# Decoder block on one core: first norm applied to a turned copy of x, keys' rotation summed on GpSimd

## The chip, the cores and the metric

One core of a Trainium2 chip runs the kernel. The metric is device time in microseconds, the median over several executions; smaller is better. Times inside an execution are read from one profiled execution and counted from the start of its span.

## What is computed

A decoder block in fp32 on x of 32 sequences x 112 tokens x 256 channels, with a context of 32 x 375 x 256:

```
x = x + self_attn(layernorm(x))             # 16 small head maps, rotary, causal softmax
x = x + cross_attn(ctx, ctx, layernorm(x))  # one head of width 256, 375 context tokens
x = x + moe(layernorm(x))                   # 8 experts 256x256, top 1 by softmax router
_rope: r1 = x1*cos - x2*sin;  r2 = x1*sin + x2*cos
_layernorm: (x - mean) / sqrt(var + 1e-5)
```

## The kernel before

The 32 sequences are taken two at a time (G = 2, 112 tokens each), so there are 16 pairs, p = 0 to 15. A prologue starts pair 0 and a part of pair 1; then steps s = 0 to 13 each do cross-attention of pair s, the softmax and output of self-attention of pair s + 1, the first norm and projections of pair s + 2, and the routing of pairs s - 1 and s - 2. A step before last (s = 14) and a last step (s = 15) have less to do, and 35 tiles of 128 routed rows go through the experts at the end. Steps 0, 1, 12 and 13 are written out, steps 2 to 11 are a loop of two steps per turn.

Every engine has its own queue, written out by hand in order, and engines wait for each other by counting semaphores. What matters here:

- TensorE (PE). `first_transposes` (L360) turns h1, the normed x of pair s + 2, to put channels on partitions; `first_product` (L369) makes queries (n = 0) and keys (n = 1); `first_v` (L381) the values; `first_scores` (L391), `first_probs_T` (L398) and `first_y` (L405) are the self-attention. `cross_queries` (L425), `cross_scores` (L437), `cross_probs_T` (L444, transposes of the exponentials xp), `cross_z` (L454) and `cross_out` (L472) are the cross-attention, `cross_transposes` (L414) turns h2.
- y and the first half of z use the same bank, so `cross_z(p)` waits for x1 of the next pair:

```
def cross_z(p, slot):
    wait(pe, d_x1, p + 2)
```

- ScalarE (ACT) applies the norms (L686, scale and bias from POOL), takes results out of PSUM (L693), and does the exponentials of self-attention (L737) and cross-attention (L768).
- VectorE (DVE) takes minima (L923, L948), statistics of the norms (L874, L882), `first_residual` (L937, forms x1 from y and x), `cross_residual` (L960), the multiplications of the rotation in `rotate` (L907 and L909, from PSUM with cos and sin from SBUF), and the sum of the rotated keys kr (`rotated_part`, L288).
- GpSimd (POOL) turns variances into reciprocal roots in `powers` (L1288 to L1293), sums the rotated queries qr (L288), adds a bias in `with_bias` (L1305) and scatters the routed rows (L1321).
- SyncE (SP) issues the loads: context (`load_ctx`, L303, waits for z of the pair before), x (`load_x`, L298), in step 0 also the experts' weights wexp and biases bexp (L319, L320).

## Time and profile before

| what | value |
|---|---|
| median of 3 runs | 316.39 us (315.57 to 316.48) |
| profiled execution, own time | 316.54 us |
| its span | 314.7 us |
| mean granted clock of TensorE | 0.978 |
| PE busy | 292.0 us (93%) |
| DVE busy | 229.2 us (73%) |
| POOL busy | 185.1 us (59%) |
| ACT busy | 181.6 us (58%) |
| PE's share of the chain that ended last | 83% |

Busy times of different engines overlap. The own time lies 1.8 us above the span because it has the start and the end around it. The chain that ended last is followed back from the last instruction, at each step to what released it. What an engine's busy time is worth depends on whether another engine waits for it at that place.

### The profile page before, as it was taken

Reading aid. Unit: us, or ns where it says so; the run is one execution under the profiler, and the core shown is the slowest. Engines: PE = TensorE matmul, PEld = TensorE weight load, DVE = VectorE, ACT = ScalarE, POOL = GpSimd, SP = SyncE. Lnnn points to the kernel's source line nnn. Section 1 sums busy time; section 2 is a strip of 40 time slices with the busy share of each in tenths; the row PEclk is TensorE's granted clock in tenths of the full one; section 3 lists DMA queues with packets and bytes.
Section 4 is the critical chain, followed back from the end, with each engine's and each line's share of the span. In section 5 each row is a group of like instructions: output and inputs, shape, how many; then the busy total and the mean of one; then the engine's idle time right before and its main releaser. Section 6 shows DMA issues by size and latency. Waiting matters only on the chain.

```text
span 314.7 us, 7204 instructions
## 1 busy us (share of the span) xinstructions
PE 292.0 (93%) x1850; PEld 253.3 (80%) x1850; DVE 229.2 (73%) x850; ACT 181.6 (58%) x577; POOL 185.1 (59%) x351
## 2 busy tenths in 40 slices
PE   8998999999999999999999999999999999699910
PEld 8886989898989898898989898989887687478810
DVE  2573778787878788888878797878886767857630
ACT  2536566657575665666666647566557557267700
POOL 2422354566657575755756665747575665777772
PEclk9999999999999999999999999999999999979985
DMA  7854494443526252525344352615173061487220
GB/s 249 308 178 189 130 424 129 178 133 140 184 88 222 57 204 59 198 59 198 82 174 122 149 167 104 216 62 209 33 209 139 27 200 40 132 280 243 84 85 13
DMA packets 16279, 47.96 MB, mean 152 GB/s; under 512 B 2711, under 2 KB 11015, under 8 KB 13952
## 3 DMA queue, kind: packets, MB, share of 16 engines
q1 hardware_dynamic: 12464, 38.19, 35.8%
q0 software_dynamic: 3504, 8.96, 8.2%
q10 hardware_dynamic: 288, 0.54, 0.5%
q8 instruction: 9, 0.15, 0.2%
q14 instruction: 14, 0.11, 0.1%
HBM read 38.73 MB, written 9.38 MB: 153 GB/s over the span
## 4 chain that ended last, share of the span: by engine, by line
PE 83%; DMA 4%; issue 4%; POOL 2%; ACT 2%; DVE 2%; POOLq 1%; SPq 0%; DVEq 0%; ACTq 0%
PE bank L437 12%; PE bank L454 12%; PE bank L472 9%; PE bank L425 8%; PE bank L369 7%; PE bank L381 5%; PE bank L391 4%; PE bank L405 4%; PE bank L550 4%; PE bank L444 3%; PE bank L360 2%; PE bank L625 2%; DMA out<-eo,eid 2%; PE bank L414 2%; POOL out L1336 2%
## 5 line engine op out<-in xcount | busy, mean ns | idle before, releaser
L1288 POOL TENSOR_SCALAR ve<-mv 112x2 f32<-112x2 f32 x48 | 10.8, 226 | 73.6 <-DVE mv L882 73.6
L1321 POOL DMA_INDIRECT routed_rows<-rowx,pos x32 | 31.9, 998 | 20.8 <-issue 17.7
L437 PE MATMUL bank<-cx,qt 128*112 128x375 f32 x128 | 43.1, 479 | 0.0
L1336 POOL DMA_INDIRECT out<-eo,eid x35 | 35.6, 1018 | 12.0 <-issue 7.1
L454 PEld LDWEIGHTS bank<-xpT,cx 128*128 128x128 f32 x336 | 39.7, 192 | 0.0
L454 PE MATMUL bank<-xpT,cx 128*128 128x112 f32 x336 | 39.6, 274 | 0.0
L550 PE MATMUL bank<-wexp,ehT 128*128 x140 | 37.1, 392 | 0.3 <-ACT ehT L729 0.3
L437 PEld LDWEIGHTS bank<-cx,qt 128*112 128x112 f32 x128 | 21.3, 177 | 13.4 <-ACT qt L775 0.2
L472 PE MATMUL bank<-wvo,zT 128*112 128x264 f32 x128 | 31.3, 386 | 0.0
L369 PE MATMUL bank<-h1T,wself 128*128 128x224 f32 x128 | 29.4, 355 | 0.3 <-ACT h1T L693 0.3
L775 ACT ACTIVATE qt<-bank,bqk 128x224 f32<-128x224 f32 x32 | 14.3, 448 | 26.1 <-PE bank L425 26.1
L425 PE MATMUL bank<-h2T,wqk 128*128 128x224 f32 x128 | 26.9, 353 | 0.9 <-ACT h2T L693 0.9
L550 PEld LDWEIGHTS bank<-wexp,ehT 128*128 128x128 f32 x140 | 25.0, 198 | 2.9 <-issue 0.6
L425 PEld LDWEIGHTS bank<-h2T,wqk 128*128 128x128 f32 x128 | 24.1, 190 | 2.4 <-issue 1.1
L288 POOL TENSOR_TENSOR qr<-tq 128x224 f32<-128x224 f32 x32 | 22.5, 724 | 5.8 <-DVE tq L909 5.8
L693 ACT ACTIVATE zT<-bank 128x224 f32<-128x224 f32 x32 | 11.1, 348 | 25.3 <-PE bank L454 23.0
L1305 POOL TENSOR_TENSOR x1b<-x,bvo 112x264 f32<-112x264 f32 x32 | 25.5, 813 | 0.0
L472 PEld LDWEIGHTS bank<-wvo,zT 128*112 128x112 f32 x128 | 21.4, 177 | 4.5
L1291 POOL TENSOR_TENSOR rs<-ve,mhalf 112x2 f32<-112x2 f32 x32 | 22.9, 715 | 2.7
L369 PEld LDWEIGHTS bank<-h1T,wself 128*128 128x128 f32 x128 | 23.0, 190 | 1.5 <-issue 0.4
L722 ACT ACTIVATE eh<-er_rows 128x256 f32<-128x256 f32 x35 | 20.6, 592 | 5.3 <-DMA er_rows<-routed_rows 5.3
L288 DVE TENSOR_TENSOR kr<-tk 128x224 f32<-128x224 f32 x32 | 22.4, 739 | 0.6
(146 smaller groups left out, 699.2 us busy)
## 6 DMA issues: line engine op xcount, KB each, us to landing
cx<-in_ctxs SPq DMA_DIRECT2D x16, 1518.0 KB, 6.4
er_rows<-routed_rows SPq DMA_DIRECT2D x35, 130.0 KB, 2.8
xs<-in_x SPq DMA_DIRECT2D x16, 224.0 KB, 2.7
wexp<-in_w_expert SPq DMA_DIRECT2D x1, 2048.0 KB, 8.6
routed_rows<-padt POOLq DMA_DIRECT2D x2, 520.0 KB, 5.3
bexp<-in_b_expert SPq DMA_DIRECT2D x1, 1024.0 KB, 10.6
wfold<-in_w_fold SPq DMA_DIRECT2D x1, 768.0 KB, 6.7
out<-eo,eid POOLq DMA_INDIRECT x35, 2.6
```

Source lines behind the costliest of these rows:

```text
L288: a = eng.tensor_tensor(dst[:, c].rearrange("p g t -> p (g t)"), t[:, 0, c], t[:, 1, 1 - c], ALU.add)
L369: m = pe.matmul(ps[:, c], wself[:, n, c], h1T[:, c].rearrange("p g t -> p (g t)"), start=True, stop=True)
L425: m = pe.matmul(ps_qt[c].rearrange("p g t -> p (g t)"), wqk[:, n, c * P:(c + 1) * P], h2T[:, n].rearrange("p g t -> p (g t)"), start=(n == ...
L437: m = pe.matmul(ps_xs[g], qt[:, c, g], cx[:, slot, g, NAT + c * S:NAT + (c + 1) * S], start=(c == 1), stop=(c == 0))
L454: m = pe.matmul(ps_z(p)[c][:, g], cx[:, slot, g, n * D + c * P:n * D + (c + 1) * P], xpT[:, g, n], start=(n == 0), stop=(n == ST - 1))
L472: m = pe.matmul(ps_o[g], zT[:, c, g], wvo[:, c], start=(c == 0), stop=(c == HALF - 1))
L550: m = pe.matmul(ps_tile[k][:, D:2 * D], ehT[:, k, c], wexp[:, bass.ds(starts[j] + c * D, D)], start=(c == 0), stop=(c == HALF - 1))
L722: act.activation(eh[:, k], er_rows[:, held, 0:D], ACT.Identity, bias=er_rows[:, held, C_SHIFT:C_SHIFT + 1], scale=er_rows[:, held, C_RSTD: ...
L1291: pool.tensor_tensor(rs[n, slot][:, :], ve[n][:, :], mhalf[0:T, :], ALU.pow).then_inc(g_pow[n], 1)
L1305: a = pool.tensor_tensor(x1b[:, slot, g], x1[:, slot, g], bvo[:, :], ALU.add)
L1321: pool.indirect_dma_start(out=scratch, out_offset=bass.IndirectOffsetOnAxis(ap=pos[:, slot, g:g + 1].bitcast(U32), axis=0), in_=row[:, slo ...
L1336: pool.indirect_dma_start(out=out_rows, out_offset=bass.IndirectOffsetOnAxis(ap=eid[:, k:k + 1], axis=0), in_=eo[:, k], in_offset=None, bo ...
```

## The change

For pairs 4 to 15 the normed x is no longer made with tokens on partitions and then transposed by PE. The host gives a second, turned copy of x (`x_turned`, channels on partitions). The scale and shift of each token are written from POOL's result to a row in DRAM (`row_norms`), read back spread to all 128 partitions (`norms`), and DVE applies them to the turned copy in two operations (`normed_turned`). A third copy of x (`xn`) is loaded earlier for the statistics, which are now taken five pairs ahead, the powers four pairs ahead. Pairs 0 to 3 are made as before. The sum for the keys, kr, moves from DVE to POOL. On PE, from step 2, the first product goes ahead of y, and `cross_transposes` between the halves of `cross_out`; ACT evacuates both halves of z before the norm of h2. The first and last lines below are cut to the core:

```diff
+            def load_stats_x(p, slot):
+                sp.dma_start(xn[:, slot], x_rows[bass.ds(p * GT, GT), :]...).then_inc(l_xn[slot], 16)
+            def load_turned_x(p, slot):
+                wait(sp, d_h1T, p - 5)
+                sp.dma_start(xT[:, slot]..., x_turned[bass.ds(p * P, P), :]).then_inc(l_xT[slot], 16)
+            def store_norms(p, slot):
+                sp.wait_ge(g_rs[0], p + 1)
+                sp.dma_start(row_norms[slot:slot + 1, :]..., rsnm[:, slot]).then_inc(s_norms[slot], 16)
+            def spread_norms(slot, stored):
+                sp.wait_ge(s_norms[slot], stored)
+                sp.dma_start(norms[:, slot]..., row_norms[slot:slot + 1, :].to_broadcast([P, 2 * GT])
+                             ).then_inc(l_norms[slot], 16)
...
 SP          def step(s, k, half):
+                load_ctx(s + 1, 1 - k)
+                if live(s + 4):
+                    load_turned_x(s + 4, k)
+                if live(s + 5):
+                    load_stats_x(s + 5, 1 - k)
+                if live(s + 3) and turned_pair:
+                    spread_norms(1 - k, (half + k) * 16)
                 if live(s + 3):
                     load_x(s + 3, 1 - k)
+                if live(s + 4):
+                    store_norms(s + 4, k)
                 if isinstance(s, int) and s == 0:
                     sp.dma_start(wexp[:, :], w_expert).then_inc(l_wexp, 16)
...
 PE                 first_probs_T(s + 1)
-                if live(s + 2):
+                if isinstance(s, int) and s < 2:
                     first_transposes(s + 2)
-                cross_probs_T(s, 0)
-                first_y(s + 1)
-                if live(s + 2):
+                    cross_probs_T(s, 0)
+                    first_y(s + 1)
                     first_product(s + 2, 0)
+                else:
+                    cross_probs_T(s, 0)
+                    first_product(s + 2, 0)
+                    first_y(s + 1)
                 cross_probs_T(s, 1)
...
                 cross_z(s, k)
+                first_v(s + 2)
+                cross_out(s, (0,))
                 cross_transposes(s + 1)
-                cross_out(s)
+                cross_out(s, (1,))
...
+            def normed_turned(p, slot, loaded):
+                dve.wait_ge(l_norms[slot], loaded)
+                dve.wait_ge(l_xT[slot], loaded)
+                dve.tensor_tensor(xT[:, slot], xT[:, slot],
+                                  norms[:, slot, 0:1].to_broadcast([P, HALF, GT]), ALU.mult).then_inc(d_scaledT, 1)
+                dve.wait_ge(d_scaledT, p - 3)
+                wait(dve, pe_v, p)
+                dve.tensor_tensor(h1T.rearrange("p c g t -> p c (g t)"), xT[:, slot],
+                                  norms[:, slot, 1:2].to_broadcast([P, HALF, GT]), ALU.add).then_inc(d_h1T, 1)
...
 DVE                route_key(s - 1)
-                first_residual(s + 1, 1 - k)
+                rotate(s + 2, 0)
+                first_residual(s + 1, 1 - k, (half + k + 1) * 16)
                 cross_sum(s)
                 cross_norm(s + 1, 1 - k)
                 norm_means(s + 1, 1)
+                rotate(s + 2, 1)
+                if live(s + 3) and not (isinstance(s, int) and s == 0):
+                    normed_turned(s + 3, 1 - k, (half + k) * 16)
+                if live(s - 1):
+                    route_scale(s - 1, 1 - k)
+                if live(s + 5):
+                    first_norm(s + 5, 1 - k, (half + 2) * 16)
+                    norm_means(s + 5, 0)
-                    rotated_keys(s + 2)
...
 POOL        def step(s, k, half):
-                if live(s + 2):
-                    powers(s + 2, 0, k)
+                if not isinstance(s, int) or s >= 2:
+                    pool.wait_ge(d_h1T, s - 1)
+                with_bias(s, k)
                 if live(s - 1):
                     powers(s - 1, 2, 1 - k)
                 if live(s - 2):
                     row_ids(s - 2, k, 16 + (half - 1) * 16 * G)
                     scatter(s - 2, k)
+                rotated(s + 2)
                 powers(s + 1, 1, 1 - k)
-                with_bias(s, k)
-                if live(s + 2):
-                    rotated(s + 2)
+                rotated_keys(s + 2)
+                if live(s + 4):
+                    powers(s + 4, 0, k, half * 16)
```

In step 13 the tables of the early tiles (`early_tiles`, `first_rows_of_tiles`, `tile_tables`) move behind all of this on DVE. A looped step is written out twice more at the end (steps 10 and 11), so the loop covers steps 2 to 9.

PE's queue in a looped step, from the first transposes of xp to the first matmul of z, before; in brackets are the semaphores waited for:

```order
L360 MATMUL bank<-cst,h 128x112 [waits a_qt,a_h1]
L360 MATMUL bank<-cst,h 128x112 x3
L444 MATMUL bank<-cst,xp 128x112 [waits a_xp]
L444 MATMUL bank<-cst,xp 128x112 x2
L405 MATMUL bank<-v,p1T 112x264 [waits a_pT,a_v]
L405 MATMUL bank<-v,p1T 112x264
L369 MATMUL bank<-h1T,wself 128x224 [waits d_tq,a_h1T]
L369 MATMUL bank<-h1T,wself 128x224
L444 MATMUL bank<-cst,xp 128x112 [waits a_xp]
L444 MATMUL bank<-cst,xp 128x112 x2
L369 MATMUL bank<-h1T,wself 128x224 [waits d_tk,a_h1T]
L454 MATMUL bank<-xpT,cx 128x112 [waits a_xpT,d_x1]
```

The same stretch after the change (L494 is cross_probs_T, L419 first_product, L455 first_y, L504 cross_z):

```order
L494 MATMUL bank<-cst,xp 128x112 [waits a_xp]
L494 MATMUL bank<-cst,xp 128x112 x2
L419 MATMUL bank<-h1T,wself 128x224 [waits d_tq,d_h1T]
L419 MATMUL bank<-h1T,wself 128x224
L455 MATMUL bank<-v,p1T 112x264 [waits a_pT,a_v]
L455 MATMUL bank<-v,p1T 112x264
L494 MATMUL bank<-cst,xp 128x112 [waits a_xp]
L494 MATMUL bank<-cst,xp 128x112 x2
L419 MATMUL bank<-h1T,wself 128x224 [waits d_tk,d_h1T]
L419 MATMUL bank<-h1T,wself 128x224
L504 MATMUL bank<-xpT,cx 128x112 [waits a_xpT,d_x1]
```

The four transposes of h1 are gone, and the product of the queries stands ahead of y; z's wait for d_x1 is the same.

DVE's queue in a looped step, from the end of the routing key to the statistics of x, before (L937 is first_residual, L907 and L909 the rotation):

```order
L948 TENSOR_REDUCE mnx<-bank 112x1 [waits a_xp]
L996 TENSOR_TENSOR oh<-cst,idx 112x16 [waits pe_rank,d_idx]
L937 SCALAR_TENSOR_TENSOR x<-bank,ri,xs 112x264 [waits g_x1b,a_h2,pe_y,d_ri1]
L952 RECIPROCAL rix<-sumx 112x2 [waits a_xp]
L874 BN_STATS st<-x 112x6 [waits d_x1]
L882 BN_AGGR mv<-st 112x2 [waits d_st1,g_ve1]
L907 TENSOR_TENSOR tq<-bank,cst 128x448 [waits g_q,pe_q]
L909 TENSOR_TENSOR tq<-bank,cst 128x448
L907 TENSOR_TENSOR tk<-bank,cst 128x448 [waits d_kr,pe_k]
L288 TENSOR_TENSOR kr<-tk 128x224 [waits pe_s,d_tk]
L1017 RECIPROCAL rowx<-sr 112x2 [waits a_er]
```

and after (L974 and L976 are the rotation, L1005 first_residual, L949 and L953 normed_turned):

```order
L1064 TENSOR_TENSOR oh<-cst,idx 112x16 [waits pe_rank,d_idx]
L974 TENSOR_TENSOR tq<-bank,cst 128x448 [waits g_q,pe_q]
L976 TENSOR_TENSOR tq<-bank,cst 128x448
L1005 SCALAR_TENSOR_TENSOR x<-bank,ri,xs 112x264 [waits g_x1b,pe_y,a_h2,d_ri1,l_x1]
L1005 SCALAR_TENSOR_TENSOR x<-bank,ri,xs 112x264
L1020 RECIPROCAL rix<-sumx 112x2 [waits a_xp]
L926 BN_STATS st<-x 112x6 [waits d_x1]
L934 BN_AGGR mv<-st 112x2 [waits d_st1,g_ve1]
L974 TENSOR_TENSOR tk<-bank,cst 128x448 [waits kr_made,pe_k]
L949 TENSOR_TENSOR xT<-xT,norms 128x448 [waits l_xT1,l_norms1]
L953 TENSOR_TENSOR h1T<-xT,norms 128x448 [waits pe_v,d_scaledT]
L1085 RECIPROCAL rowx<-sr 112x2 [waits a_er]
```

The rotation of the queries now stands ahead of first_residual, that of the keys behind the statistics; the sum for kr is gone, and two operations on the turned copy stand in its place.

SP's queue in steps 0 and 1 after the change. Before, the rows of xT, xn, row_norms and norms aren't there, and wexp follows the load of xs:

```order
L343 DMA cx<-in_ctxs 128x3036
L327 DMA xT<-in_x_turned 128x448
L322 DMA xn<-in_x 112x2x256 [waits d_st0]
L316 DMA xs<-in_x 112x2x256 [waits d_x1]
L333 DMA row_norms<-rsnm 112x4x1 [waits g_rs0]
L367 DMA wexp<-in_w_expert 128x4096
L368 DMA bexp<-in_b_expert 128x2048
L343 DMA cx<-in_ctxs 128x3036 [waits pe_z]
L338 DMA norms<-row_norms 128x448 [waits s_norms0]
```

The large loads of step 0 now stand behind the first store of norms, and the first spread of norms behind those loads.

## Rows read from the trace of the kernel before

**Rows 1.** The page, busy time of each engine.
```profile
PE 292.0 (93%) x1850; PEld 253.3 (80%) x1850; DVE 229.2 (73%) x850; ACT 181.6 (58%) x577; POOL 185.1 (59%) x351
```
**Rows 2.** Windows, steps 10 and 11: span, busy PE, PEld, DVE, ACT, POOL, clock, DMA, GB/s.
```profile
173.20:187.83 14.63, 14.63 (x99) 12.83 (x98) 12.22 (x44) 9.15 (x31) 9.21 (x19) 1.00 0.41 140
187.83:202.46 14.63, 14.63 (x99) 12.84 (x98) 12.03 (x44) 9.26 (x31) 9.16 (x19) 1.00 0.42 138
```
**Rows 3.** Chain of waits in step 10: start us, us, what (L360: transposes of h1).
```profile
178.62 0.48 PE bank L360 x4
179.10 0.29 PE bank L444 x3
```
**Rows 4.** Timeline of weight loads, steps 10 and 11: start us, us, engine, line, operation.
```profile
175.65 2.17 PEld L437 LDWEIGHTS bank<-cx,qt 128*112 128x112 f32 x8
178.87 0.30 PEld L444 LDWEIGHTS bank<-cst,xp 112*128 112x128 f32 x3
181.80 2.84 PEld L454 LDWEIGHTS bank<-xpT,cx 128*128 128x128 f32 x24
...
190.31 2.17 PEld L437 LDWEIGHTS bank<-cx,qt 128*112 128x112 f32 x8
193.48 0.36 PEld L444 LDWEIGHTS bank<-cst,xp 112*128 112x128 f32 x3
```
**Rows 5.** Timeline of ACT, end of the first cross exponential, steps 10 and 11.
```profile
178.63 0.19 ACT L768 ACTIVATION_READ_ACCUMULATOR xp<-bank,mnx 112x1 f32 x1
...
193.07 0.19 ACT L768 ACTIVATION_READ_ACCUMULATOR xp<-bank,mnx 112x1 f32 x1
```
**Rows 6.** Timeline of weight loads, step 14; in brackets idle before and releaser.
```profile
234.25 2.17 PEld L437 LDWEIGHTS bank<-cx,qt 128*112 128x112 f32 x8
...
237.52 0.30 PEld L444 LDWEIGHTS bank<-cst,xp 112*128 112x128 f32 x3 [0.52 <-ACT xp L768]
```
**Rows 7.** Timeline of DVE, step 10: residual, rotation, sum of keys.
```profile
180.43 0.89 DVE L937 SCALAR_TENSOR_TENSOR x<-bank,ri,xs 112x264 f32<-112x264 f32 x2 [0.63 <-PE bank L405]
...
182.98 0.61 DVE L909 TENSOR_TENSOR tq<-bank,cst 128x448 f32<-128x448 f32 x1
183.51 0.61 DVE L907 TENSOR_TENSOR tk<-bank,cst 128x448 f32<-128x448 f32 x1
...
184.68 1.50 DVE L288 TENSOR_TENSOR kr<-tk 128x224 f32<-128x224 f32 x2
```
**Rows 8.** Timeline of PE and DVE in the prologue, pair 0.
```profile
10.97 1.75 PE L369 MATMUL bank<-h1T,wself 128*128 128x224 f32 x8 [0.30 <-ACT h1T L693]
...
12.00 0.62 DVE L907 TENSOR_TENSOR tq<-bank,cst 128x448 f32<-128x448 f32 x1 [1.42 <-PE bank L369]
...
13.07 0.61 DVE L907 TENSOR_TENSOR tk<-bank,cst 128x448 f32<-128x448 f32 x1
...
14.25 0.81 DVE L288 TENSOR_TENSOR kr<-tk 128x224 f32<-128x224 f32 x2
```
**Rows 9.** Timeline of PE: y in step 10, product and z's loads in step 0.
```profile
179.22 1.10 PE L405 MATMUL bank<-v,p1T 112*112 112x264 f32 x4
...
33.97 0.92 PE L369 MATMUL bank<-h1T,wself 128*128 128x224 f32 x4
...
35.60 1.50 PEld L454 LDWEIGHTS bank<-xpT,cx 128*128 128x128 f32 x12
```
**Rows 10.** Timeline of DVE, minimum of self-attention in steps 2 and 11.
```profile
59.06 0.28 DVE L923 CUSTOM_DVE_ANT_0 sm<-bank,cst 112x112 f32<-112x112 f32 x1 [0.35 <-PE bank L391]
...
190.86 0.28 DVE L923 CUSTOM_DVE_ANT_0 sm<-bank,cst 112x112 f32<-112x112 f32 x1 [0.54 <-PE bank L391]
```
**Rows 11.** Timeline of POOL, step 10: start of powers, bias, sum of queries.
```profile
182.77 0.23 POOL L1288 TENSOR_SCALAR ve<-mv 112x2 f32<-112x2 f32 x1 [1.69 <-DVE mv L882]
...
184.33 1.60 POOL L1305 TENSOR_TENSOR x1b<-x,bvo 112x264 f32<-112x264 f32 x2
185.89 1.42 POOL L288 TENSOR_TENSOR qr<-tq 128x224 f32<-128x224 f32 x2
```
**Rows 12.** SP's timeline, step 0; landings of cx after 38; all DMA issues of cx.
```profile
35.54 0.46 SPq L319 DMA_DIRECT2D wexp<-in_w_expert  x1
...
38.65 0.33 SPq L303 DMA_DIRECT2D cx<-in_ctxs  x1
...
DMA to landing us min/median/max: 6.4/9.0/11.6
...
cx<-in_ctxs SPq DMA_DIRECT2D x16, 1518.0 KB, 6.4
```

More of the change, by code:

```diff
@@ L116, in build @@
         h1T = sb("h1T", [P, HALF, G, T])
+        xn = sb("xn", [T, 2, G, D])
+        xT = sb("xT", [P, 2, HALF, GT])
+        rsnm = sb("rsnm", [T, 2, 2, G])
+        norms = sb("norms", [P, 2, 2, GT])
         tq = sb("tq", [P, 2, HALF, GT])
@@ L228, in build @@
         l_x = [sem(f"l_x{n}") for n in range(2)]
+        l_xn = [sem(f"l_xn{n}") for n in range(2)]
+        l_xT = [sem(f"l_xT{n}") for n in range(2)]
+        s_norms = [sem(f"s_norms{n}") for n in range(2)]
+        l_norms = [sem(f"l_norms{n}") for n in range(2)]
+        d_scaledT, d_h1T = sem("d_scaledT"), sem("d_h1T")
         l_cx = [sem(f"l_cx{n}") for n in range(2)]
@@ L272, in steps @@
                 step(s, s % 2, s // 2)
-            with eng.Fori(1, NP // 2 - 2) as i:
+            with eng.Fori(1, NP // 2 - 3) as i:
                 for k in range(2):
                     step(i * 2 + k, k, i)
-            for s in range(NP - 4, NP - 2):
+            for s in range(NP - 6, NP - 2):
                 step(s, s % 2, s // 2)
@@ L299, in load_x @@
                              ).then_inc(l_x[slot], 16)
+            def load_stats_x(p, slot):
+                if not isinstance(p, int) or p >= 5:
+                    wait(sp, d_st[0], p - 1)
+                sp.dma_start(xn[:, slot], x_rows[bass.ds(p * GT, GT), :].rearrange("(g t) d -> t g d", g=G)
+                             ).then_inc(l_xn[slot], 16)
+            def load_turned_x(p, slot):
+                wait(sp, d_h1T, p - 5)
+                sp.dma_start(xT[:, slot].rearrange("p c n -> p (c n)"), x_turned[bass.ds(p * P, P), :]
+                             ).then_inc(l_xT[slot], 16)
+            def store_norms(p, slot):
+                sp.wait_ge(g_rs[0], p + 1)
+                with nc.allow_non_contiguous_dma(reason="448 words, to be read back as one row"):
+                    sp.dma_start(row_norms[slot:slot + 1, :].rearrange("o (v g t) -> t (o v) g", v=2, g=G), rsnm[:, slot]
+                                 ).then_inc(s_norms[slot], 16)
+            def spread_norms(slot, stored):
+                sp.wait_ge(s_norms[slot], stored)
+                sp.dma_start(norms[:, slot].rearrange("p v n -> p (v n)"), row_norms[slot:slot + 1, :].to_broadcast([P, 2 * GT])
+                             ).then_inc(l_norms[slot], 16)
             def load_ctx(p, slot):
@@ L1179, in step_before_last @@
                 route_key(s - 1)
-                first_residual(s + 1, 1 - k)
+                first_residual(s + 1, 1 - k, (half + k + 1) * 16)
                 cross_sum(s)
@@ L1232, in _ @@
             first_sum(0)
-            first_residual(0, 0)
+            first_residual(0, 0, 16)
             cross_norm(0, 0)
@@ L1279, in _, with powers @@
             pool.wait_ge(g_id, 1)
-            def powers(p, n, slot):
+            def powers(p, n, slot, stored=0):
                 wait(pool, d_mv[n], p + 1)
-                if n < 2:
-                    wait(pool, (a_h1, a_h2)[n], p - 1)
+                if n == 1:
+                    wait(pool, a_h2, p - 1)
                 if n == 0:
+                    if isinstance(p, int) and p < 6:
+                        wait(pool, a_h1, p - 1)
+                    else:
+                        pool.wait_ge(s_norms[slot], stored)
                     wait(pool, d_std, p - 1)
@@ L1383, in _ @@
             powers(0, 1, 0)
+            powers(2, 0, 0)
+            pool.wait_ge(g_rs[0], 3)
+            powers(3, 0, 1)
             steps(pool, step)
@@ L1472 @@
     arrays = {
-        "x": a["x"], "ctxs": both, "consts": constants(),
+        "x": a["x"], "x_turned": turned, "ctxs": both, "consts": constants(),
         "w_self": np.concatenate([head_blocks(a[f"L0_attn_w_{n}"]) for n in "qk"], axis=1),
```

88 lines of the change are left out of this document (50 added, 38 removed).

## The prediction

> **What bounds the kernel now.** I read the page first, for the shares. TensorE (PE) is busy for 292.0 of 314.7 us [rows 1]. Then the windows, one per looped step. In a step of 14.63 us PE is busy for all 14.63, at full granted clock, and VectorE (DVE) for 12.0 to 12.2 [rows 2]. Then the chain of waits, which in the loop runs on PE alone: each step's period is the sum of PE's own work. In that chain the four transposes of h1, which the change takes out, hold 0.48 us [rows 3]. The open question is whether something else is already waiting just under this work. So last I read PE's weight loads, since a wait of PE shows there first, beside the end of the first exponential of the cross-attention on ScalarE (ACT).
>
> In step 10 the first load for xp starts at 178.87 [rows 4], and the exponential it reads ends at 178.63 + 0.19 = 178.82 [rows 5]. With the 0.05 us that a semaphore takes, PE has no slack. In step 11 the load starts at 193.48, the exponential ends at 193.26, so the slack is 0.17. One step of the kernel before has no h1 transposes at all, step 14. There the same load comes 3.27 us after the first load of the cross scores (234.25 to 237.52) and has waited 0.52 for the exponential [rows 6], whereas with the transposes in between it comes 3.22 us (step 10) and 3.17 us (step 11) after it [rows 4]. So the transposes fill time in which PE would wait for scores, minimum and exponential anyway.
>
> **The change, part by part.** The sum is made against the profiled execution, 316.54 us (span 314.7). The median of the runs shown, 316.39, is 0.15 below it, which I neglect.
>
> 1. *Transposes out of steps 2 to 13 (12 steps).* By work alone 12 x 0.48 = 5.8 us. By the slack above: 0 in the looped even steps, 0.17 in the odd ones, some 0.1 on average. I take 0.1; the ends are 0 and 0.48.
>
> 2. *ACT loses norm (2 x 0.59) and the evacuation (0.55) of h1T.* ACT is busy 9.2 of 14.63 us and its chain to the exponential starts at DVE's minima, so nothing ends earlier: 0. The second exponential may start 0.2 earlier, but PE reaches it after y and the product, so 0 as well.
>
> 3. *DVE turns the queries before it forms x1.* This is the part that counts. cross_z waits for d_x1 of first_residual(s + 1), since z and y share a bank. Now first_residual starts at 180.43 in step 10, ends at 181.32, and z's first load at 181.80 waits for nothing [rows 4, 7]. After the change, DVE's queue has rotate(s + 2, 0) ahead of it. From the prologue, where a product stands alone: its matmuls start at 10.97, the rotation at 12.00, so 1.03 us later, and its two multiplications take 1.07 (12.00 to 13.07) [rows 8]. first_residual takes 0.89 [rows 7], and 0.05 passes to PE. Product, rotation, residual: 1.03 + 1.07 + 0.89 + 0.05 = 3.04 us from the product's start to z.
>  - Steps 2 to 13: PE now does the product directly behind the first transposes of xp, at the place of y, 179.22 in step 10's time [rows 9]. z can load at 182.26 instead of 181.80: 0.46 late. Less the 0.1 of part 1 that is 0.36 a step, 4.3 us in 12 steps. Ends: 0.2 and 0.7 a step.
>  - Steps 0 and 1: there PE keeps the old order, y first and the product after it, but DVE's order is changed all the same. The product starts at 33.97 [rows 9], z can load at 37.01 instead of 35.60: 1.41. Step 1 has the same spacing, so 2.8 us for both. PE has no idle time behind z that could give this back [rows 2].
>
> 4. *DVE's load.* It loses the sum for kr, 1.50 us [rows 7], and gains two operations of 128 x 448. Their price isn't in the trace; the nearest rows are a multiplication of 128 x 448 with one operand in PSUM, 0.53 from one start to the next, and two sums of 128 x 224 from SBUF, 0.81 with POOL issuing a DMA and 1.50 beside POOL's sums [rows 7, 8]. So each costs 0.55 to 1.4; I take 0.6 for the first and 1.0 for the second, since the sum on h1T must wait for first_v (which reads the old h1T) and then meets POOL's sum for kr. DVE is then ready for the next cross_residual some 0.1 us after PE, and for the next minimum, where it now waits 0.54 in odd steps [rows 10], still about 0.25 early. Cost 0, but with that cover alone. The Trainium skill has a rule on this (SBUF — State Buffer, Who interferes with whom): a VectorE instruction with two SBUF inputs and a GpSimd instruction that reads SBUF exclude each other, and the second is held until the first has ended. The two prices of kr agree with it; by it every normed operation that meets a sum is held for a whole one, which is the second rival below, with 334.4 us.
>
> 5. *POOL gains the sum for kr*, 1.42 like qr's [rows 11]: it is busy 9.2 of 14.63 us [rows 2], and scores want kr only 3 us after it is done. The four operations of powers(s + 4, 0) are only moved. Cost 0.
>
> 6. *SP's queue.* Per step two loads of 224 KB, a store of 448 single words and a spread of the stored row are added. In the loop store_norms waits for the end of POOL's step, so the context load behind it is issued about 3 us later than now; it lands after 6.4 us [rows 12] and is wanted 15 us later: 0. In step 0 it is otherwise. POOL reaches the end of powers(4, 0) so: queries turned at 36.1, sum 1.4; norms of x1 known at 38.2, powers 1.6 [rows 11]; keys' sum 1.4; powers 1.6, at 43.0. Behind this store stand wexp and bexp, now issued at 35.54 [rows 12] and then at 43.5. Those and the next context, 4590 KB, took from 35.54 to 38.65 + 11.6 = 50.3, thus 3.2 us per 1000 KB. The spread of norms 4 waits for its store and is issued behind them and behind 448 KB of x: 5038 KB, 16.1 us, so it lands at 59.7 if the queue serves in order. Behind it on DVE stand both normed operations and route_scale (1.8), statistics of x (1.2), the next residual and its statistics (2.2): the minimum of step 2 at 64.9. It is now at 59.06 [rows 10], with the 2.8 of part 3 at 61.8. Late by 3.1 us; PE waits that long for the exponential. Ends 0 and 6.
>
> 7. *Prologue and end.* Two more statistics of 1.2 us on DVE lie in its waits for POOL and PE, and the tables of the early tiles come 3 us later, still ahead of their use in step 14 within some tenths: 0, ends 0 and 0.5. h2's norm comes up to 0.9 later, and the first half of cross_out now covers it: 0.
>
> Sum: 316.5 + 2.8 + 4.3 + 3.1 = **326.7 us**.
>
> **The rivals.**
> - *Norms in time.* The small spread is served beside the large loads, or the store ends sooner: part 6 falls away, 323.6. For it: 16 engines share a queue. Against: the context behind wexp took 11.6 us where others take 6.4 [rows 12].
> - *DVE becomes the bound.* Both normed operations and the scaling are held by POOL's sums and powers. That adds 0.9 us to DVE; beyond the 0.25 in hand the period grows by 0.64 a step, 12 x 0.64 = 7.7: 334.4. For it: kr at 1.50 against 0.81. Against: POOL's small operations should be short readers.
> - *Faster.* z's wait never ends last, because the earlier product brings the rotation out of the way, the chain to the exponential tightens with a lighter ACT, and nothing of parts 3 and 6 shows. The full 5.8 us come: 310.7. It decides when z's load comes less than 2.93 us after xp's and xp's less than 3.0 after the scores'. Against: step 14, and 3.04 us counted from rows.
> - *Nothing.* The loop gains its 5.8, but steps 0 and 1 and the late norms cost 2.8 + 3.1: 316.6.
>
> **How the numbers follow.** Forecast 0.52, norms in time 0.18, DVE bound 0.15, faster 0.09, nothing 0.06. About 0.3% can be told from no change. Three cases lie above that: slower 0.85, faster 0.09, same 0.06. The range runs from 319 (0.2 a step, norms in time) to 334 (0.7 a step and 6 us of late norms, or most of the DVE case); it leaves out the faster case, the null and a little on top.
>
> **What would show it.** In the changed profile: (a) PE's load for z waits for DVE's x, 1.4 us in steps 0 and 1 and about 0.4 in each looped step; (b) the load for xp waits for ACT by some 0.4 us in place of the transposes; (c) the period of a looped step is 15.0 us; (d) DVE stands still once, in step 1, for the DMA of norms, and step 2 starts late; (e) PE's busy share falls though it does less. If the period is 14.2, parts 1 and 3 are wrong; if it is 15.5 with DVE never idle, part 4 is.

## The result, and the profile after

The changed kernel takes 361.27 us (360.58 to 366.45, 4 runs) against 315.98 for the kernel before (4 runs, one more than in the table above): a ratio of 1.1449, 95% interval 1.1421 to 1.1476. The run of 366.45 us was in a slower state, at a lower granted clock than the other three, and is left out of the ratio. The forecast was 326.7 with a range up to 334, so the sign was right and the size was far off: 45 us were lost, not 10. The profiled execution has a span of 359.4 us.

The page: busy time of each engine, all packets, and the shares of the chain that ended last:

```profile
PE 302.4 (84%) x1802; PEld 247.7 (69%) x1802; DVE 224.3 (62%) x846; ACT 164.3 (46%) x541; POOL 200.6 (56%) x379
...
DMA packets 28426, 56.50 MB, mean 157 GB/s; under 512 B 8871, under 2 KB 23159, under 8 KB 26096
...
PE 41%; DMA 24%; DVE 11%; issue 10%; POOL 9%; ACT 2%; POOLq 1%; DVEq 1%; SPq 0%; ACTq 0%
```

Against [rows 1], no engine is busy for a larger share than before: PE falls from 93% to 84%. A quarter of the chain is DMA, where the loop of before ran on PE alone. Packets rise from 16279 to 28426 for a traffic of 56.50 instead of 47.96 MB.

The waits that grew, by engine, line and what they wait for; then total, times and longest in us:

```profile
ACT p L789 <- DVE mn L990: 55.6, 13, 12.2
...
DVE xT L949 <- DMA norms<-row_norms: 46.0, 9, 11.8
...
POOL x1b L1387 <- DVE h1T L953: 30.4, 7, 9.7
...
PE bank L487 <- DVE rowx L1028: 21.6, 4, 9.3
...
PEld bank L504 <- DVE x L1005: 8.0, 14, 1.3
```

One wait is new and large: VectorE at `normed_turned` for the spread norms, in 9 of 12 steps. Its 46.0 us are close to the 45 us lost. The longer waits of ACT, POOL and PE around it are for the most part the same time handed on. Behind the waiting operation in DVE's queue stand the next statistics and the next residual of the cross attention, and POOL's `with_bias` waits for h1T by order; PE then waits at the cross scores. The wait that the prediction had counted on, z's loads for x1, is there with 8.0 us in 14 steps.

SP's queue around one such step, and DVE at the end of it (start us, us, engine, line, operation):

```profile
120.67 0.33 SPq L333 DMA_DIRECT2D row_norms<-rsnm  x1
121.26 0.35 SPq L343 DMA_DIRECT2D cx<-in_ctxs  x1
121.81 0.35 SPq L327 DMA_DIRECT2D xT<-in_x_turned  x1
122.37 0.33 SPq L322 DMA_DIRECT2D xn<-in_x  x1
128.97 0.33 SPq L338 DMA_DIRECT2D norms<-row_norms  x1
```

```profile
137.85 0.62 DVE L949 TENSOR_TENSOR xT<-xT,norms 128x448 f32<-128x448 f32 x1 [6.57 <-DMA norms<-row_norms]
138.51 0.62 DVE L953 TENSOR_TENSOR h1T<-xT,norms 128x448 f32<-128x448 f32 x1
```

The spread may go only when the store has landed, 128.97 - 120.67 = 8.3 us later, and its data is used 8.9 us after that. The round trip is 17.2 us. DVE was at its place at 137.85 - 6.57 = 131.28, so it would have had to be done in 10.6. The windows show what the queue does meanwhile (columns as in [rows 2]):

```profile
122.00:130.00 8.00, 7.87 (x47) 5.91 (x46) 6.55 (x31) 4.10 (x16) 4.80 (x10) 1.00 0.98 44
130.00:138.00 8.00, 7.85 (x59) 7.06 (x58) 1.43 (x5) 4.05 (x13) 3.94 (x10) 1.00 1.20 323
138.00:142.00 4.00, 0.00 (x0) 0.00 (x0) 3.21 (x11) 0.00 (x0) 1.44 (x2) 0.96 1.37 46
142.00:146.00 4.00, 3.76 (x8) 2.09 (x9) 2.94 (x17) 0.91 (x5) 1.53 (x5) 0.61 0.49 24
```

From 122 to 130, while the 1.8 KB store is under way, the queue moves 44 GB/s though 1966 KB of context and x (1518, 224 and 224) are already issued behind it. Once it is through, 323 GB/s flow. The issues by the page (KB each, median us to landing) say the same; context landed in 6.4 us before [rows 12]:

```profile
cx<-in_ctxs SPq DMA_DIRECT2D x16, 1518.0 KB, 14.0
...
xn<-in_x SPq DMA_DIRECT2D x13, 224.0 KB, 13.2
...
norms<-row_norms SPq DMA_DIRECT2D x12, 224.0 KB, 8.7
...
row_norms<-rsnm SPq DMA_DIRECT2D x12, 1.8 KB, 9.8
```

The Trainium skill (DMA: Bandwidth & Descriptors, Queues, rings and completion order) says that each DMA engine takes the descriptors of a ring in order; the large loads that stand still behind 1.8 KB, at 44 GB/s, agree with it.

### The profile page after: what moved, and what is told of

The parts are those of the page before. It is cut to its first block, busy times and chain, and to the rows that moved or that the text cites. A ratio compares the mean times of both kernels' runs of the same rounds, so it can differ in the third digit from the quotient of the medians.

```text
span 359.4 us, 7124 instructions
## 1 busy us (share of the span) xinstructions
PE 302.4 (84%) x1802; PEld 247.7 (69%) x1802; DVE 224.3 (62%) x846; ACT 164.3 (46%) x541; POOL 200.6 (56%) x379
## 2 busy tenths in 40 slices
DMA packets 28426, 56.50 MB, mean 157 GB/s; under 512 B 8871, under 2 KB 23159, under 8 KB 26096
## 4 chain that ended last, share of the span: by engine, by line
PE 41%; DMA 24%; DVE 11%; issue 10%; POOL 9%; ACT 2%; POOLq 1%; DVEq 1%; SPq 0%; ACTq 0%
DMA norms<-row_norms 12%; PE bank L487 11%; DMA row_norms<-rsnm 7%; PE bank L504 5%; PE bank L522 4%; DMA out<-eo,eid 4%; PE bank L475 3%; PE bank L455 3%; POOL out L1418 3%; PE bank L419 3%; DVE x L1005 2%; PE bank L431 2%; PE bank L441 2%; PE bank L600 2%; PE bank L513 2%
## 5 line engine op out<-in xcount | busy, mean ns | idle before, releaser
L487 PE MATMUL bank<-cx,qt 128*112 128x375 f32 x128 | 54.0, 574 | 28.3 <-DVE rowx L1028 21.6
L487 PEld LDWEIGHTS bank<-cx,qt 128*112 128x112 f32 x128 | 25.6, 212 | 47.4 <-issue 37.8
L504 PEld LDWEIGHTS bank<-xpT,cx 128*128 128x128 f32 x336 | 38.6, 192 | 8.0 <-DVE x L1005 8.0
L504 PE MATMUL bank<-xpT,cx 128*128 128x112 f32 x336 | 41.0, 279 | 3.1 <-DVE x L1005 2.0
L1365 POOL TENSOR_SCALAR ve<-mv 112x2 f32<-112x2 f32 x48 | 12.1, 252 | 54.5 <-DVE mv L934 53.2
L1387 POOL TENSOR_TENSOR x1b<-x,bvo 112x264 f32<-112x264 f32 x32 | 23.3, 747 | 30.4 <-DVE h1T L953 30.4
L789 ACT ACTIVATE p<-sm,mn 112x112 f32<-112x112 f32 x32 | 12.1, 380 | 56.0 <-DVE mn L990 55.6
L949 DVE TENSOR_TENSOR xT<-xT,norms 128x448 f32<-128x448 f32 x12 | 7.8, 654 | 46.0 <-DMA norms<-row_norms 46.0
L600 PE MATMUL bank<-wexp,ehT 128*128 x140 | 35.8, 382 | 0.3 <-ACT ehT L781 0.3
L306 POOL TENSOR_TENSOR qr<-tq 128x224 f32<-128x224 f32 x32 | 20.4, 655 | 24.3 <-DVE tq L976 23.9
L522 PE MATMUL bank<-wvo,zT 128*112 128x264 f32 x128 | 33.6, 386 | 0.0
L419 PE MATMUL bank<-h1T,wself 128*128 128x224 f32 x128 | 29.6, 356 | 0.4 <-ACT h1T L745 0.4
L419 PEld LDWEIGHTS bank<-h1T,wself 128*128 128x128 f32 x128 | 22.1, 190 | 0.6 <-issue 0.4
```

Of the source, the lines that this page charges most:

```text
L306: a = eng.tensor_tensor(dst[:, c].rearrange("p g t -> p (g t)"), t[:, 0, c], t[:, 1, 1 - c], ALU.add)
L419: m = pe.matmul(ps[:, c], wself[:, n, c], h1T[:, c].rearrange("p g t -> p (g t)"), start=True, stop=True)
L487: m = pe.matmul(ps_xs[g], qt[:, c, g], cx[:, slot, g, NAT + c * S:NAT + (c + 1) * S], start=(c == 1), stop=(c == 0))
L504: m = pe.matmul(ps_z(p)[c][:, g], cx[:, slot, g, n * D + c * P:n * D + (c + 1) * P], xpT[:, g, n], start=(n == 0), stop=(n == ST - 1))
L522: m = pe.matmul(ps_o[g], zT[:, c, g], wvo[:, c], start=(c == 0), stop=(c == HALF - 1))
L600: m = pe.matmul(ps_tile[k][:, D:2 * D], ehT[:, k, c], wexp[:, bass.ds(starts[j] + c * D, D)], start=(c == 0), stop=(c == HALF - 1))
```

## The experiments

My theory after the result: the round trip of the norms costs the 35 us beyond the forecast, and in it the store of 448 single words. The rival: what is left over is the order of the rotation (parts 3 and 4). The ratios are to the kernel before.

### The round trip

**a.** No store and no spread in the steps:

```
-                    spread_norms(1 - k, (half + k) * 16)
-                    store_norms(s + 4, k)
+            for n in range(2):
+                spread_norms(n)      # once, from x_turned
```

> The change without its round trip: no store of norms, no spread per step; the two tiles of norms are loaded once in the prologue from a row of the turned x, so the values are not the reference's. Theory R (the round trip is the whole surprise, what is left is what parts 3 and 1 of the prediction counted): about 323.5 us, a looped step of 15.0 us, DVE waits for no norms. Theory B (POOL's sums hold the two new DVE operations, or POOL became too long): 330 or more. Theory C (the two added loads of x already choke the queue): over 335, with the context landing far later than 6.4 us.

Measured 320.52 us (1.0159, 1.0134 to 1.0184), 3 us under what I gave. So of the 45 us lost, 361.27 - 320.52 = 40.8 are the round trip. The rest behaves much as parts 1 and 3 have it. The loads for the cross scores (L484), for xp (L491) and for z (L501), from the timeline of weight loads in steps 0, 2, 9 and 10:

```profile
36.60 2.75 PEld L501 LDWEIGHTS bank<-xpT,cx 128*128 128x128 f32 x24 [1.33 <-DVE x L1002]
...
60.70 2.17 PEld L484 LDWEIGHTS bank<-cx,qt 128*112 128x112 f32 x8
...
165.84 2.17 PEld L484 LDWEIGHTS bank<-cx,qt 128*112 128x112 f32 x8
...
168.85 0.30 PEld L491 LDWEIGHTS bank<-cst,xp 112*128 112x128 f32 x3 [0.25 <-ACT xp L817]
...
172.18 2.75 PEld L501 LDWEIGHTS bank<-xpT,cx 128*128 128x128 f32 x24 [0.44 <-DVE x L1002]
...
180.62 2.17 PEld L484 LDWEIGHTS bank<-cx,qt 128*112 128x112 f32 x8
...
183.51 0.30 PEld L491 LDWEIGHTS bank<-cst,xp 112*128 112x128 f32 x3
```

z waits 1.33 us in step 0 (1.41 forecast) and 0.44 in a looped step (0.46 forecast). The eight looped steps (2 to 9), from 60.70 to 180.62, last 14.99 on average against 14.63; from step 10 on they last 14.66.

**b.** The spread alone, from a row that needs no store:

```
-                    spread_norms(1 - k, (half + k) * 16)
+                    wait(sp, d_scaledT, s - 2 if isinstance(s, int) else 0)
+                    spread_norms(1 - k)
-                    store_norms(s + 4, k)
```

> The change without the store; the spread to 128 partitions is kept in every step, read from a row of the turned x at once, so the values are not the reference's. If the store of 448 single words costs the time: within 1 us of a_no_round_trip, the spread lands in time. If the spread of one row to 128 partitions is the slow transfer: over 340.

Measured 322.12 us (1.0205, 1.0178 to 1.0233), 1.6 above a, a little more than the 1 us I gave: spreading 224 KB per step is nearly free.

**c.** The store alone, with nobody waiting for its row:

```
-                    spread_norms(1 - k, (half + k) * 16)
+            for n in range(2):
+                spread_norms(n)      # once, from x_turned
```

> The change with the store of 448 single words kept in every step but no spread behind it; the norms are loaded once, so the values are not the reference's. If the store blocks the queue by itself: 8 us of full DMA share at under 100 GB/s per step and the context lands after 14 us, but nobody waits for the store, so the time stays near a_no_round_trip (within 3 us). If the context itself is late for PE: over 335.

Measured 336.64 us (1.0692, 1.0634 to 1.075). I had missed this: a store whose result no one reads costs 16.1 us over a. What it delays is seen in the waits and issues of this run:

```profile
DVE st L925 <- DMA xn<-in_x: 14.7, 5, 7.7
...
cx<-in_ctxs SPq DMA_DIRECT2D x16, 1518.0 KB, 12.8
...
xn<-in_x SPq DMA_DIRECT2D x13, 224.0 KB, 13.7
```

DVE stands for xn, which is queued behind the store (14.7 us, and 22.4% of the chain is that DMA). From 82 to 90 us, right behind a store, the queue moves 40 GB/s, and from 90 to 97 it moves 310. When the store itself lands is not in this trace, since nothing waits for it.

**d.** The same norms in 112 pieces of 16 bytes, token by token; DVE then reads them in steps of 16 bytes:

```
-                    sp.dma_start(row_norms[...].rearrange("o (v g t) -> t (o v) g", ...), rsnm[:, slot])
+                    sp.dma_start(row_norms[...].rearrange("o (t v g) -> (o t) (v g)", ...),
+                                 rsnm[:, slot].rearrange("t v g -> t (v g)"))
```

> The change with the norms stored token by token, 112 pieces of 16 bytes in place of 448 of 4, and read by DVE at a stride of 4 words; nothing left out. If the time of the store goes by its number of pieces: the store lands after some 3 us instead of 8.9, the round trip shrinks by 6 us a step and most of the waits for norms go: 330 us, range 324 to 340. If it goes by something else (the order behind the context): still over 350.

Measured 333.42 us (1.0571, 1.0548 to 1.0593): 27.9 us of the 40.8 come back by the shape of a 1.8 KB store, though DVE's reads in steps of 16 bytes cost something of their own (below, n). The issues of this run:

```profile
DMA packets 24394, 56.50 MB, mean 171 GB/s; under 512 B 4839, under 2 KB 19127, under 8 KB 22064
...
cx<-in_ctxs SPq DMA_DIRECT2D x16, 1518.0 KB, 7.7
...
xn<-in_x SPq DMA_DIRECT2D x13, 224.0 KB, 8.1
...
norms<-row_norms SPq DMA_DIRECT2D x12, 224.0 KB, 8.3
...
row_norms<-rsnm SPq DMA_DIRECT2D x12, 1.8 KB, 1.4
```

28426 - 24394 = 4032 packets fewer, which is 12 stores times (448 - 112): a packet is a piece. Fewer pieces are also larger pieces here, so no run shows which of the two counts. The store lands after 1.4 instead of 9.8 us and the context after 7.7 instead of 14.0. The spread still lands late (8.3), behind context and x.

**e.** As d, with the spread ahead of context and x in SP's queue, and in step 0 the experts' weights and biases ahead of the first store:

```
+                if live(s + 3) and turned_pair:
+                    spread_norms(1 - k, (half + k) * 16)
                 ... context, xT and xn ...
-                    spread_norms(1 - k, (half + k) * 16)
```

> d_store_rows with SP's queue in another order: the spread of norms goes ahead of the context and the two added loads of x, and in step 0 wexp and bexp go ahead of the first store. Nothing left out. If what is left of the round trip (10 us of waits for norms in d_store_rows, and the late statistics of x) comes from standing behind the context: the waits for norms vanish and the time is that of a_no_round_trip plus a little, 321 to 323 us. If the 112 pieces still block the queue: over 328.

Measured 324.78 us (1.029, 1.0275 to 1.0305), 1.8 us over what I gave; the wait of DVE for norms is gone. The complete computation is then within 4.3 us of a; what these 4.3 us are was not isolated. That its 324.8 lies near the forecast's 326.7 is in part luck: the forecast's 3.1 us for late norms aren't in it, and DVE's two operations take longer than priced (0.970 and 1.222 us against 0.6 and 1.0).

### The order of the rotation

**l.** The kernel before with one line moved on DVE:

```
+                if live(s + 2):
+                    rotate(s + 2, 0)
                 first_residual(s + 1, 1 - k)
                 ...
-                    rotate(s + 2, 0)
```

> The kernel before with one edit: VectorE reads the rotation of the queries of pair s + 2 ahead of the first residual of step s, as the change does it, with everything else of before left as it was (transposes on TensorE, keys summed on VectorE). TensorE still makes those products behind the output projection y. If the wait of z's loads for x1 grows as in steps 0 and 1 of a_no_round_trip (+1.3 us each), 14 steps give 14 x 1.3 = 18 us: 334 us, between 325 and 338. If VectorE has the product early enough to be done with it before y ends, or if other slack takes it up: under 319.

Measured 339.56 us (1.0756, 1.0732 to 1.0781), just over the top of what I gave. One step of its weight loads:

```profile
183.82 2.75 PEld L454 LDWEIGHTS bank<-xpT,cx 128*128 128x128 f32 x24 [1.34 <-DVE x L937]
...
187.99 0.39 PEld L414 LDWEIGHTS bank<-cst,h 112*128 112x128 f32 x4 [0.48 <-ACT h L686]
```

z's wait for x1 is 1.34 us in each step, 18.7 in all, and h2's norm, which follows x1, is late too, 7.6 in all. So the chain through x1 has no slack: what stands ahead of x1 on DVE is paid on PE. The change pays only 0.44 of it in steps 2 to 13, where its PE has the product ahead of y, and 1.33 in steps 0 and 1, where PE has y first (a).

**f.** As a, with the residual ahead of the rotation and y first on PE:

```
PE   +                    first_y(s + 1)
     +                    first_product(s + 2, 0)      # was ahead of y
DVE  +                first_residual(s + 1, 1 - k, ...)
     +                rotate(s + 2, 0)                 # was ahead of the residual
```

> a_no_round_trip (norms loaded once, values not the reference's) with DVE's old order back: first_residual ahead of the rotation of the queries, and y ahead of the product on PE. Theory Z (z waits for x1 behind the rotation): steps 0 and 1 fall back by 1.3 us each and a looped step from 15.0 by 0.35 to some 14.6, together 5 us less than a_no_round_trip: 315.5 us. Rival (the looped step is longer for DVE's load, not its order): 319 to 321, as a_no_round_trip.

Measured 323.86 us (1.0265, 1.0252 to 1.0279), a miss: not 5 us faster than a but 3.3 slower. z's wait is gone. In its place h2's norm is late:

```profile
POOL qr L306 <- DVE tq L973: 37.1, 16, 5.2
...
PEld bank L461 <- ACT h L735: 9.1, 16, 1.0
```

In the change POOL has the sum of the queries ahead of the powers for h2. POOL waits for the rotation, and the powers behind it wait too.

**i.** As e, with f's order on DVE, and on PE the product ahead of the first transposes of xp, where PE waits for the exponential:

```
+                    first_product(s + 2, 0)
                     cross_probs_T(s, 0)
-                    first_product(s + 2, 0)
```

> e_rows_ctx_late with first_residual ahead of the rotation on DVE, and on PE from step 2 the product of the queries ahead of the first transposes of xp, where PE would wait for the exponential, y behind them. Nothing left out. If both waits (for the exponential, for x1) are covered so: a looped step of 14.3 to 14.5, 311 to 314 us. If the residual still ends last: some 315.5, as f_residual_first.

Measured 332.64 us (1.0542, 1.0528 to 1.0555), a miss for the same reason: PE's loads for h2 wait 17.1 us for ACT's norm.

**j.** As e, in the order of before on all three engines (y, then product; residual, norm, then both rotations; powers for h2, then the sums):

```
DVE  -                rotate(s + 2, 0)
                      first_residual(s + 1, 1 - k, (half + k + 1) * 16)
                      ...
     +                rotate(s + 2, 0)
POOL -                rotated(s + 2)
                      powers(s + 1, 1, 1 - k)
     +                rotated(s + 2)
```

> The change with three edits kept or made: the norms are stored in 112 pieces of 16 bytes and spread ahead of the loads of context and x (as e_rows_ctx_late), TensorE has y of step s ahead of the product of pair s + 2, and VectorE and POOL have the order of before (residual, its sum and norm, then the rotation; POOL's powers of the step's own norm ahead of its half of the rotation). My theory has two causes for what is left at e_rows_ctx_late (324.8 us): the rotation ahead of the residual (some 5 us, as a_no_round_trip shows), and some 4 us for the round trip. With the first gone: 319.5 us, between 317 and 322. If f_residual_first's wait comes back (PE for the norm of the second half step, some 0.5 us a step) it is over 323. If the order gives back everything: 316.5.

Measured 329.13 us (1.0436, 1.0409 to 1.0462): slower than e, a miss. The durations have grown. DVE, then POOL, in one step:

```profile
180.23 1.27 DVE L950 TENSOR_TENSOR xT<-xT,norms 128x448 f32<-128x448 f32 x1
181.53 1.33 DVE L953 TENSOR_TENSOR h1T<-xT,norms 128x448 f32<-128x448 f32 x1
```

```profile
179.98 2.05 POOL L306 TENSOR_TENSOR qr<-tq 128x224 f32<-128x224 f32 x2
182.00 2.02 POOL L306 TENSOR_TENSOR kr<-tk 128x224 f32<-128x224 f32 x2
```

DVE's operations take 1.27 and 1.33 where e, with the same reads in steps of 16 bytes, has 0.970 and 1.222 (medians), and two of POOL's sums together take 2.05 and 2.02 where a single one in e has a median of 0.656. The order of before puts `normed_turned` beside POOL's sums.

**m** and **n** take that apart without the transfers of norms in the steps. m is a in j's order; n is m with the norms read in steps of 16 bytes:

```
+                by_token = norms[:, slot].rearrange("p a n -> p (a n)").rearrange("p (t v g) -> p v g t", v=2, g=G)
```

> As a_no_round_trip (no store and no spread in the steps, the norms are loaded once from another row, so the scale and shift of pairs 4 to 15 are other numbers), in the order of j_rows_old_order: y of step s ahead of the product of pair s + 2 on TensorE, residual and norm ahead of the rotation on VectorE, POOL's powers for h2 ahead of its sums of the rotation. If the order alone is what a_no_round_trip loses: 316.5 us, between 315.5 and 317.5. If two engines on on-chip data slow each other, VectorE's two operations of normed_turned, now beside POOL's four sums, go from 0.61 and 0.67 us to over 0.9 each, POOL's sums beside them from 0.65 to over 1, though the reads are contiguous, and the time stays at a_no_round_trip's 320.5 us or above.

> As m_no_round_trip_old_order, with one edit: normed_turned reads the spread norms in steps of 16 bytes, as d, e and j do (the numbers it reads are others again; which data it reads changes no time). If j_rows_old_order is slow by the engines' work alone: 1.27 and 1.34 us for the two operations and about 328 us, between 326 and 330. If by its transfers: under 323.

Measured: m 321.21 us (1.0177, 1.0143 to 1.0211), n 327.75 (1.0405, 1.0363 to 1.0447). m's time is the one given for engines that slow each other, but only one of DVE's two operations has grown. n has j's durations (medians 1.27 and 1.34) and nearly j's time, so j is slow by its engines and hardly by its DMA; 6.5 us lie between n and m, which differ in the step of the reads alone. m has the contention alone: DVE's multiplication goes from 0.614 in a to a median of 0.896, its sum stays at 0.648, and POOL's pairs take 1.66 instead of 1.27. In m DVE, not PE, has become late (DVE, then POOL's first pair of sums, then PE and DVE):

```profile
172.97 0.90 DVE L946 TENSOR_TENSOR xT<-xT,norms 128x448 f32<-128x448 f32 x1
...
176.73 0.25 DVE L931 BATCH_NORM_AGGREGATE mv<-st 112x2 f32<-112x6 f32 x2 [0.65 <-POOL nmean L1361]
```

```profile
172.72 1.66 POOL L306 TENSOR_TENSOR qr<-tq 128x224 f32<-128x224 f32 x2
```

```profile
177.87 1.02 PE L438 MATMUL bank<-kr,qr 128*112 128x112 f32 x8
...
179.82 0.28 DVE L987 CUSTOM_DVE_ANT_0 sm<-bank,cst 112x112 f32<-112x112 f32 x1
```

The minimum of the self-attention starts 1.95 us after the scores' first matmul. In the trace of before it was 1.31 (from 189.55 to the 190.86 of [rows 10]), and DVE waited for PE there. The later minimum makes the softmax late, and PE waits for it (6.2 us) and for the next exponential (7.6 us). So the order of before costs about as much as the order of the change (321.21 against 320.52), by another wait.

The Trainium skill (SBUF — State Buffer, Who interferes with whom) says that a VectorE instruction with two SBUF inputs and a GpSimd instruction that reads SBUF contend, and that the one that comes second is held. m agrees: POOL's first sum starts at 172.72 and takes 0.65 alone, so a multiplication held from 172.97 would wait up to 0.40, and it is 0.29 longer than in a. DVE's sum, which starts at 174.21 ahead of POOL's second pair (174.34), keeps its 0.65, and there the pair takes 1.66.

The Trainium skill (SBUF — State Buffer, Door 1: The DMA port swizzle) speaks of 16-byte lines in SBUF and a penalty for each access that crosses to a new one. d agrees, in a step in which POOL stands idle beside both operations: 0.95 and 0.95 us for reads in steps of 16 bytes (at 61.35 and 62.33), 0.614 and 0.674 in a. The 1.222 us of e is not this alone: its addition at 165.62 meets a small operation of POOL at 166.09, which takes 0.85 us instead of 0.22.

**k.** As j, with the product ahead of the first transposes of xp on PE:

> As j_rows_old_order, but TensorE has the product of the queries of pair s + 2 ahead of the first transposes of the cross attention's weights (from step 2 on), in the time in which it waits for the exponential anyway (4.2 to 5.9 us in all, 0.4 us a step). The product takes about 0.45 us a step and then lies inside that wait: 12 x 0.4 = 4.8 us less than j_rows_old_order, so 314.7 us if that is 319.5 us. If the exponential isn't what those transposes wait for once the product stands ahead of them, or the norm of that pair isn't there so early, it is no faster than j_rows_old_order, and slower by the wait for normed_turned.

Measured 329.8 us (1.0445, 1.041 to 1.048), no different from j.

### The parts of the change alone, in the kernel before

**g.** Without the first norm, its transposes and its copy out for pairs 4 to 15:

```
-                if live(s + 2):
+                if isinstance(s, int) and s < 2:
                     first_transposes(s + 2)
```

> The kernel before without the first norm's application, transposes and evacuation for pairs 4 to 15: h1T of pair 3 is used for all of them, so the values are not the reference's; all else stays. If the transposes only fill a wait for the exponential (part 1 of the prediction: 0.1 us a step): 1 to 2 us below before, 314.5, and PE's load for xp waits for ACT in each step. If PE's work alone sets the period: 5.8 us below, 310.

Measured 316.0 us (1.0021, 1.0012 to 1.0031), where I gave 314.5. Leaving out the transposes gives nothing, and the loads for xp now wait 5.9 us for the exponential.

**q.** As g, with the product of the queries ahead of the transposes of xp, to fill that wait:

> As g_before_no_transposes (the kernel before without the norm, its transposes and its copy out for pairs 4 to 15: these pairs use the normed x of pair 3), with one edit: from step 2 on TensorE has the product of the queries of pair s + 2 ahead of the first transposes of the cross attention's weights, where it waited 5.9 us in all for the exponential. If work can be put into that wait, 5.9 us less idle time: 310.5 us, between 309 and 312; this would be the most that leaving the transposes out can give. If the wait only moves to the next instruction: 316.0 within 1.

Measured 318.38 us (1.0087, 1.0053 to 1.012): slower than g, and above both cases. A step of its weight loads:

```profile
180.02 0.68 PEld L369 LDWEIGHTS bank<-h1T,wself 128*128 128x128 f32 x4
180.70 0.43 PEld L444 LDWEIGHTS bank<-cst,xp 112*128 112x128 f32 x3
181.08 0.72 PEld L405 LDWEIGHTS bank<-v,p1T 112*112 112x112 f32 x4
...
183.28 2.75 PEld L454 LDWEIGHTS bank<-xpT,cx 128*128 128x128 f32 x24 [0.34 <-DVE x L939]
...
187.44 0.39 PEld L414 LDWEIGHTS bank<-cst,h 112*128 112x128 f32 x4 [0.48 <-ACT h L688]
```

The wait for the exponential is filled, y comes later, and x1 and with it z (0.34) and h2's norm (0.48) are late. Work on PE ahead of y is paid behind y.

**h.** Only the keys' sum moved to POOL:

```
DVE  -                    rotated_keys(s + 2)
POOL +                    rotated_keys(s + 2)
```

> The kernel before with one edit: VectorE no longer sums the keys' half of the rotation (1.50 us in each step, beside a few tenths for reading the second half); POOL does it right behind the queries' half, in two pieces of 0.64 us. The prediction's parts 4 and 5 say that neither queue ends the step: 316.0 us within 1.0. If VectorE bounds the steps (the rival with a bound engine), 1.5 x 14 = 21 us less time on it shows as up to 10 us faster, under 312. If POOL's order bounds (its powers for the second norm of the step stand behind the rotation, the wait that f_residual_first met), 1.3 us later on POOL shows as up to 1.3 x 14 = 18 us slower, over 320.

Measured 315.22 us (0.9984, 0.9967 to 1.0002). VectorE's busy time falls from 229.2 to 206.8 us and the time stays: this half of the change costs nothing and gives at most 0.3%. None of the versions is measurably faster than the kernel before.

## Why the prediction was wrong, by its own steps

1. *Transposes out.* Right in substance: 0.1 us a step (1.2 in all) was allowed, g gives nothing as a whole, and the reason (PE waits for the exponential instead) shows as 5.9 us. The size varies by step (point 3). What the prediction didn't see is a second limit just under the first, the chain through y and x1 (q).
2. *ACT.* Its share falls and nothing ends earlier for it; no run isolates it.
3. *Rotation ahead of x1.* Right in mechanism and size for steps 0 and 1 (1.33 against 1.41) and for z's wait in the loop (0.44 against 0.46). Parts 1 and 3 together were 7.1 us; a shows 320.52 - 315.73 = 4.8, 315.73 being the kernel before on that chip. From one load of the cross scores to another, against the kernel before: steps 0 and 1 take 31.54 us against 29.01, so 2.5 more (2.8 forecast); the eight looped steps 119.92 against 117.15, so 0.35 more each (0.36 forecast); steps 10 to 13 58.63 against 58.60, where the sum had 1.4. In step 10 of a the load for xp comes without a wait, at 183.51, so 2.89 us after the scores' first load (180.62) instead of 3.22 [rows 4]: there the missing transposes give 0.33 and not 0.1, which pays most of z's 0.44. Steps 10 to 13 are those written out behind the loop; why the exponential comes earlier only there stays open. What is left of the difference lies ahead of step 0 and behind step 13, and no run isolates it.
4. *DVE's load.* Priced at 0.6 and 1.0 us, 0.62 and 0.62 in the changed kernel, whose operations mostly come after a long wait and meet no sum, and 0.614 and 0.674 in a, without that wait: the second was priced too high. That POOL's small operations would hardly matter is not borne out by e. That the cover was thin was right, and m and j show what it costs once it is gone. The case with DVE as the bound did not occur in the changed kernel.
5. *POOL.* Right: h.
6. *SP's queue.* **This step failed.** The sum had no term for the store itself. Of the loop it said that the context load behind it is issued about 3 us later, lands after 6.4 us as before, and costs 0; only step 0 was charged, with 3.1 us for late norms. No reason was given for putting a store of 448 single words at nothing. It takes 9.8 us to land in the changed kernel (median), holds up all that is issued behind it (context 14.0 us), and makes the round trip 17.2 us where the step has room for 10.6. That is 40.8 us by a, of which 27.9 hang on the shape of the store (d), and the larger part of the rest on where the spread stands in the queue (e). In step 1 the norms were used at 66.12, forecast 59.7: the mechanism that was seen once, in step 0, was at work in nine steps.
7. *Prologue and end.* No new wait appears there.
8. *Range.* Its lower end, 319, adds 0.2 a step in 12 steps to 316.5 and leaves out the 2.8 us of steps 0 and 1 that the same list has; with them it would be 321.7.

Of what the text said to look for, (a) and (e) came true, and (b) in 8 steps. (c), a period of 15.0, is true of a only; and (d), one stop for the norms in step 1, came 9 times. The rivals had no case in which the store itself blocks the queue; with norms in time, where the small spread is served beside the large loads, 0.18 stood on the opposite.

## What to carry to other kernels

Price a DMA by its pieces as well as its bytes, and ask what is queued behind it: 1.8 KB in 448 pieces held up 2 MB, and the same bytes in 112 pieces hardly did (the context landed after 7.7 us instead of 14.0). When data goes out to DRAM and comes back within a loop, add store, wait, issue and load, with what stands ahead of each in the queue, and set the sum against the time from producer to consumer; beyond that the engine that uses the data stands still in the loop, as DVE did here for 46.0 us. And before taking work off the busiest engine, look for the second chain that ends within some tenths of the first, since here neither the removal (g) nor a new order (q) gave anything.

## What the hardware showed that I had not expected

- A store of 448 pieces of 4 bytes lands after 9.8 us (median, changed kernel), one of 112 pieces of 16 bytes after 1.4 us (d). Behind the former the queue runs at 44 GB/s for 8 us, then at 323; with no one reading the stored row it is 40 and then 310 (c).
- DVE and POOL lengthen each other's operations: alone 0.614 us (DVE) and 0.65 (POOL), beside each other 0.90 and up to 1.05 (m). With DVE's reads in steps of 16 bytes its operation takes 0.95 alone (d), and beside POOL's sums 1.27, theirs up to 1.43 (n).
- A wait costs more than its length. PE was idle from 138 to 142, and from 142 to 146 the granted clock was 0.61, where its first half has 0.50, the 1.2 GHz level:

```profile
142.00:144.00 2.00, 1.76 (x3) 1.07 (x4) 1.37 (x8) 0.00 (x0) 0.48 (x3) 0.50 0.78 30
```

  The eight matmuls of the cross scores take 4.16 us there. In an undisturbed step they take 2.69. First such a step, then the matmuls after the wait:

```profile
158.59 2.69 PE L487 MATMUL bank<-cx,qt 128*112 128x375 f32 x8
```

```profile
142.24 4.16 PE L487 MATMUL bank<-cx,qt 128*112 128x375 f32 x8 [4.39 <-DVE rowx L1028]
```

It is the main reason why PE is busy for 302.4 us with 48 matmuls fewer, against 292.0 before [rows 1]: the cross scores alone are busy for 54.0 us, and were for 43.1.
